# A linear-attention block with an eight-expert layer: the order of the first stage, its bias rows and its weight maxima are changed

**Profiler page.** How to read it: one execution, slowest core, us unless ns; L and a number is a source line. 1 busy time by engine, 2 the same in 40 slices (tenths; PEclk the granted TensorE clock), 3 DMA queues, 4 the chain that set the end, 5 groups by cost and what they waited for, 6 DMA issues and landing times.

```text
span 407.4 us, 8336 instructions
## 1 busy us (share of the span) xinstructions
PE 309.9 (76%) x2455; PEld 239.9 (59%) x2455; DVE 296.0 (73%) x707; ACT 193.3 (47%) x479; POOL 279.8 (69%) x249
## 2 busy tenths in 40 slices
PE   0799696986899895899932478999999999993000
PEld 0588564654666663566721357888788888882000
DVE  3988938877799899599993577777577766773067
ACT  2488505377511510413130436767667777672063
POOL 3469615999945888888767463787787887887600
PEclk9999989898999997999975569999999999999555
DMA  7990000000000000000111042321433322211198
GB/s 204 315 267 2 1 2 1 1 0 2 0 2 0 28 28 26 26 28 27 34 46 52 21 125 68 83 72 49 131 90 92 87 80 81 60 41 53 45 370 249
DMA packets 24064, 29.41 MB, mean 72 GB/s; under 512 B 3819, under 2 KB 18675, under 8 KB 24022
## 3 DMA queue, kind: packets, MB, share of 16 engines
q1 hardware_dynamic: 18582, 18.99, 15.8%
q0 software_dynamic: 4544, 9.38, 7.2%
q10 hardware_dynamic: 896, 0.50, 0.4%
HBM read 16.19 MB, written 12.67 MB: 71 GB/s over the span
## 4 chain that ended last, share of the span: by engine, by line
DVE 27%; issue 22%; PE 21%; POOL 17%; ACT 7%; DMA 4%; SPq 0%; POOLq 0%; DVEq 0%; ACTq 0%
POOL y_rows L504 13%; PE ps L1175 6%; DVE work L839 5%; DVE nd L845 4%; POOL x_rows L468 3%; PE ps L1174 3%; DVE y_s L856 2%; PE ps L1148 2%; DVE wm L747 2%; ACT xs L603 2%; DVE x L1110 2%; DMA x<-in_L_attn_x_dram 2%; DVE qk L742 1%; PE ps L1150 1%; DVE rd L853 1%
## 5 line engine op out<-in xcount | busy, mean ns | idle before, releaser
L504 POOL DMA_INDIRECT y_rows<-kvt,yid x78 | 95.3, 1222 | 30.1 <-issue 21.6
L438 POOL TENSOR_TENSOR kvt<-qk,v 128x1024 f32<-128x1024 f32 x32 | 67.6, 2137 | 28.2 <-PE ps L1179 17.5
L468 POOL DMA_INDIRECT x_rows<-rows,pos_i x64 | 66.2, 1034 | 30.2 <-issue 17.3
L1175 PE MATMUL ps<-kvt,tri 128*128 128x384 f32 (+1 forms) x192 | 71.6, 486 | 10.6 <-DVE work L839 10.6
L669 ACT ACTIVATE wraw<-ps,b1s 128x256 f32<-128x256 f32 x156 | 61.3, 477 | 2.9 <-PE ps L1344 2.3
L1175 PEld LDWEIGHTS ps<-kvt,tri 128*128 128x128 f32 x192 | 38.0, 205 | 31.9 <-issue 16.2
L1058 DVE CAST wraw<-wraw 128x1024 f16<-128x1024 f32 x39 | 27.3, 700 | 34.1 <-ACT wraw L669 32.7
L839 DVE TENSOR_TENSOR work<-ps,qk 128x1152 f32<-128x1152 f32 x32 | 42.3, 1351 | 10.9 <-PE ps L1179 10.7
L1062 DVE TENSOR_TENSOR wraw<-wraw 128x1024 f16<-128x1024 f32 x39 | 47.8, 1225 | 1.3
L1342 PE MATMUL ps<-wraw,w1h 128*128 128x256 f16 x156 | 43.1, 276 | 0.5 <-ACT wraw L654 0.3
L1343 PE MATMUL ps<-wraw,w1h 128*128 128x256 f16 x156 | 43.0, 276 | 0.0
(11 more groups left out here) (211 smaller groups left out, 643.7 us busy)
## 6 DMA issues: line engine op xcount, KB each, us to landing
wraw<-x_rows SPq DMA_DIRECT2D x39, 130.0 KB, 2.3
qk<-y_rows SPq DMA_DIRECT2D x8, 512.0 KB, 6.6
wraw<-in_L_ffn_W_dram SPq DMA_DIRECT2D x1, 2048.0 KB, 12.2
out_dram<-x SPq DMA_DIRECT2D x8, 256.0 KB, 4.4
x<-in_L_attn_x_dram SPq DMA_DIRECT2D x3, 512.0 KB, 10.1
y_rows<-kvt,yid POOLq DMA_INDIRECT x78, 2.4
x_rows<-empty SPq DMA_DIRECT2D x9, 130.0 KB, 4.4
x_rows<-rows,pos_i POOLq DMA_INDIRECT x64, 2.3
```

Of the source, the lines that this page charges most:

```text
L438: nc.gpsimd.tensor_tensor(kvt[:, u % RING, a].rearrange("p (j h i) -> p j h i", j=DH, i=DH), k.unsqueeze(1).broadcast_to([P, DH, H, DH]), ...
L468: nc.gpsimd.indirect_dma_start(out=x_rows, out_offset=bass.IndirectOffsetOnAxis(ap=pos_i[:, c, t:t + 1], axis=0), in_=rows[:, t, :], in_of ...
L504: nc.gpsimd.indirect_dma_start(out=y_rows, in_=ysb[:, n % YG, g], in_offset=None, out_offset=bass.IndirectOffsetOnAxis(ap=yid[:, n, g:g + ...
L1175: nc.tensor.matmul(o, tri[:, :], kv[a][:, cols], start=(a == 0), stop=True)
```

**Starting point.**

| what | value |
|---|---|
| median of 3 runs | 409.15 us (407.8 to 410.81) |
| profiled execution, its own time | 409.2 us |
| span of the profiled execution | 407.4 us |
| PE busy | 309.9 us (76%) |
| DVE busy | 296.0 us (73%) |
| POOL busy | 279.8 us (69%) |
| ACT busy | 193.3 us (47%) |
| mean granted TensorE clock | 0.898 of full speed |

**Computes.**

```python
def attention(x, W_attn, b_attn, W_proj, b_proj):
    q, k, v = split(x @ W_attn + b_attn)          # 128 -> 3 * 128
    q, k = elu(heads(q)) + 1.0, elu(heads(k)) + 1.0
    # scan over the 256 tokens of a sequence
    kv = kv + k[..., :, None] * v[..., None, :]
    ksum = ksum + k
    y = (q @ kv) / (q @ ksum + 1e-6)
    return y @ W_proj + b_proj

def experts(x, W1, b1, W2, b2, Wr, br):
    route = softmax(x @ Wr + br)                  # 8 experts, the top 2 kept
    routed = top2(route) / sum(top2(route))
    out_e = relu(x @ W1[e] + b1[e]) @ W2[e] + b2[e]   # 128 -> 512 -> 128
    return sum(routed[e] * out_e)

x = x + attention(layernorm(x))
x = x + experts(layernorm(x))
```

**Patch.** The three bias pieces are held in three rows (one for each piece), made by five operations over three partitions ahead of the statistics, and the bias matmuls go over three rows, ahead of the wait for the turned input. TensorE turns the identity 14 times before its first input, and ScalarE runs one exp before it, so that its table is loaded. Four small loads move from ScalarE's queue to SyncE's, behind the weights. One weight maximum is taken in unit 3 and in each of the units 6 to 15, and the last five in steps 0 and 1. The scales are formed in steps 2 and 3, casting moves to steps 2 to 5 and the low parts to steps 3 to 6. The first prefix sum waits no more for the maxima.

```diff
-    B_ROWS = 96
+    PIECES = 3
...
+    WARM_TURNS = 14
+    MAX_UNITS = [3, 6, 7, 8, 9, 10, 11, 12, 13, 14, 15]
...
-        bias_qk = sb("bias_qk", [B_ROWS, TPU, 2 * D], BF16)
-        bias_v = sb("bias_v", [B_ROWS, TPU, D], BF16)
+        bias3 = sb("bias3", [PIECES, 3 * D], BF16)
         bproj = sb("bproj", [P, D])
-        ones_b = sb("ones_b", [B_ROWS, P], BF16)
...
+        unit = sb("unit", [P, 1])
+        less = sb("less", [PIECES, 2])
...
                          w2_d.rearrange("e (c p) d -> p e c d", p=P)).then_inc(w2_in, 16)
+            sp.dma_start(b1r[:, :], b1_d.rearrange("e (c p) -> (e c) p", p=P)).then_inc(small_in[5], 16)
+            sp.dma_start(b2r[:, :], b2_d).then_inc(small_in[6], 16)
+            sp.dma_start(wr[:, :], wr_d).then_inc(small_in[3], 16)
+            sp.dma_start(br[:, :], br_d.partition_broadcast(P)).then_inc(small_in[4], 16)
             sp.wait_ge(empty_done, 1)
...
             nc.gpsimd.memset(neghalf[:], -0.5).then_inc(const_done, 1)
             nc.gpsimd.memset(neg1[:], -1.0).then_inc(const_done, 1)
             nc.gpsimd.memset(den_eps[:], DEN_EPS).then_inc(const_done, 1)
-            nc.gpsimd.memset(ones_b[:], 1.0).then_inc(const_done, 1)
-            nc.gpsimd.memset(bias_qk[:], 0.0).then_inc(const_done, 1)
-            nc.gpsimd.memset(bias_v[:], 0.0).then_inc(const_done, 1)
-            pool.wait_ge(pchain, 2)
+            nc.gpsimd.memset(ones3[:], 1.0).then_inc(const_done, 1)
+            nc.gpsimd.memset(less[:], -1.0).then_inc(pchain, 1)
+            pool.wait_ge(pchain, 3)
+            nc.gpsimd.affine_select(out=less[:], in_=less[:], compare_op=ALU.is_ge, fill=0.0, base=-1,
+                                    pattern=[[-1, 2]], channel_multiplier=1).then_inc(const_done, 1)
...
-                if s >= 1:
+                if s >= 3:
                     for n in range(low, min(low + 4, 2 * E)):
                         weights_low(n)
                     low = min(low + 4, 2 * E)
...
-            act.dma_start(bias_in[:, :], bqkv_d.partition_broadcast(B_ROWS)).then_inc(small_in[0], 16)
+            act.dma_start(bias_in[:, :], bqkv_d.partition_broadcast(PIECES)).then_inc(small_in[0], 16)
             act.dma_start(wqkv[:, :], wqkv_d).then_inc(wq_in, 16)
+            act.wait_ge(const_done, 7)
+            nc.scalar.activation(unit[:, :], neg1[:, :], ACT.Exp, bias=neg1[:, :])
             act.dma_start(bproj[:, :], bproj_d.partition_broadcast(P)).then_inc(small_in[1], 16)
             act.dma_start(wproj[:, :], wproj_d).then_inc(small_in[2], 16)
-            act.dma_start(wr[:, :], wr_d).then_inc(small_in[3], 16)
-            act.dma_start(br[:, :], br_d.partition_broadcast(P)).then_inc(small_in[4], 16)
-            act.dma_start(b1r[:, :], b1_d.rearrange("e (c p) -> (e c) p", p=P)).then_inc(small_in[5], 16)
-            act.dma_start(b2r[:, :], b2_d).then_inc(small_in[6], 16)
 
             def norm(u):
...
-            act.wait_ge(const_done, 8)
             for u in range(AHEAD):
                 norm(u)
             for u in range(U):
@@ -630,11 +633,11 @@
...
-                if s == 0:
+                if s == 2:
                     act.wait_ge(scale_done, 1)
                     nc.scalar.activation(b1s[:], b1T[:], ACT.Copy, scale=sc[:, 17:18]).then_inc(b1s_done, 1)
-                if s < E // W_CHUNK:
-                    for e in range(s * W_CHUNK, (s + 1) * W_CHUNK):
+                if 2 <= s < 2 + E // W_CHUNK:
+                    for e in range((s - 2) * W_CHUNK, (s - 1) * W_CHUNK):
                         cast_weights(e)
                 if s - 2 in ended_by:
                     norm_2(ended_by[s - 2])
...
+            dve.wait_ge(small_in[0], 16)
+            dve.wait_ge(const_done, 7)
+            link(nc.vector.tensor_scalar(bias_in[:, 0:2 * D], bias_in[:, 0:2 * D], 1.0, None, ALU.add))
+            link(nc.vector.tensor_copy(bias_high[:, :], bias_in[:, :]))
+            link(nc.vector.scalar_tensor_tensor(out=bias_rest[:, :], in0=bias_high[:, :], scalar=less[:, 0:1], in1=bias_in[:, :],
+                                                op0=ALU.mult, op1=ALU.add))
+            link(nc.vector.tensor_copy(bias_next[:, :], bias_rest[:, :]))
+            nc.vector.scalar_tensor_tensor(out=bias3[:, :], in0=bias_next[:, :], scalar=less[:, 1:2], in1=bias_rest[:, :],
+                                           op0=ALU.mult, op1=ALU.add).then_inc(bias_done, 1)
+
+            def maxima(n0, n1):
...
+            def maxima(n0, n1):
+                for n in range(n0, n1):
+                    dve.wait_ge((w1_in, w2_in)[n // E], 16)
+                    weights_max(n % E, n // E)
+
             for g in range(2):
                 dve.wait_ge(x_in[g], 16)
                 stats(LN_TILES[g], LN_TILES[g + 1])
                 group_moments(g)
 
-            dve.wait_ge(small_in[0], 16)
-            link(nc.vector.tensor_scalar(bias_in[:, 0:2 * D], bias_in[:, 0:2 * D], 1.0, None, ALU.add))
-            link(nc.vector.tensor_copy(bias_high[:, :], bias_in[:, :]))
-            link(nc.vector.tensor_tensor(bias_rest[:, :], bias_in[:, :], bias_high[:, :], ALU.subtract))
-            link(nc.vector.tensor_copy(bias_mid[:, :], bias_rest[:, :]))
-            dve.wait_ge(const_done, 8)
-
...
-            def bias_pieces(out, cols):
-
-                n = cols.stop - cols.start
-                twice = lambda a: a.unsqueeze(1).broadcast_to([1, TPU, n])
-                nc.vector.tensor_copy(out[0:1], twice(bias_high[0:1, cols])).then_inc(bias_done, 1)
-                nc.vector.tensor_copy(out[32:33], twice(bias_mid[32:33, cols])).then_inc(bias_done, 1)
-                nc.vector.tensor_tensor(out[64:65], twice(bias_rest[64:65, cols]), twice(bias_mid[64:65, cols]),
-                                        ALU.subtract).then_inc(bias_done, 1)
-
-            bias_pieces(bias_qk, slice(0, 2 * D))
-            bias_pieces(bias_v, slice(2 * D, 3 * D))
-
-
             copy_xT(0)
+            dve.wait_ge(x_in[2], 16)
+            stats(LN_TILES[2], LN_TILES[2] + 4)
             copy_xT(1)
-            dve.wait_ge(x_in[2], 16)
-            stats(LN_TILES[2], LN_TILES[3])
+            stats(LN_TILES[2] + 4, LN_TILES[3])
             group_moments(2)
             for u in range(U):
...
                 g = 3 + u // 4
@@ -788,16 +787,14 @@
                 if u + 2 < U:
                     copy_xT(u + 2)
                 phi(u)
-                if u >= 8:
-                    w = (u - 8) // 4
-                    dve.wait_ge((w1_in, w2_in)[w], 16)
-                    for e in range((u - 8) % 4 * 2, (u - 8) % 4 * 2 + 2):
-                        weights_max(e, w)
-
-            dve.wait_ge(b1T_out, 1)
-            nc.vector.tensor_reduce(sc[:, 2:3], b1T[:, :], AX.X, ALU.max, apply_absolute_value=True).then_inc(wmax_done, 1)
-            dve.wait_ge(chain, count["chain"])
-            nc.vector.tensor_reduce(sc[:, 0:2], wm[:, :, :], AX.X, ALU.max).then_inc(wmax_done, 1)
+                if u in MAX_UNITS:
+                    maxima(MAX_UNITS.index(u), MAX_UNITS.index(u) + 1)
+
+            def maxima_over_columns():
+                dve.wait_ge(b1T_out, 1)
+                nc.vector.tensor_reduce(sc[:, 2:3], b1T[:, :], AX.X, ALU.max, apply_absolute_value=True).then_inc(wmax_done, 1)
+                dve.wait_ge(chain, count["chain"])
+                nc.vector.tensor_reduce(sc[:, 0:2], wm[:, :, :], AX.X, ALU.max).then_inc(wmax_done, 1)
...
@@ -818,6 +815,8 @@
                 link(nc.vector.tensor_scalar(sc[:, 17:18], sc[:, 16:17], H_TOP, None, ALU.mult))
                 link(nc.vector.tensor_scalar(sc[:, 12:13], sc[:, 17:18], 1.0 / X_SCALE, None, ALU.mult))
                 nc.vector.tensor_copy(sc[:, 18:19], sc[:, 12:13]).then_inc(scale_done, 1)
+
+            def bias_scales():
                 link(nc.vector.tensor_tensor(sc[:, 19:20], sc[:, 17:18], sc[:, 13:14], ALU.mult))
...
-            dve.wait_ge(late_done, 16)
-            maxima_over_partitions()
+            dve.wait_ge(late_done, 15)
+            dve.wait_ge(phi_done, U)
             for s in range(U):
-                for a in range(TPU):
-                    multiply(s, a)
-                    if s == 0 and a == 0:
-                        dve.wait_ge(wall_done, 1)
-                        link(nc.vector.tensor_copy(sc[:, 4:7], ps[:, 6, T + P:T + P + 3]))
+                multiply(s, 0)
+                if s == 0:
+                    maxima(len(MAX_UNITS), len(MAX_UNITS) + 3)
+                if s == 1:
+                    maxima(len(MAX_UNITS) + 3, 2 * E)
+                    maxima_over_columns()
+                multiply(s, 1)
+                if s == 2:
+                    maxima_over_partitions()
                 reduce(s, 0)
+                if s == 2:
+                    dve.wait_ge(wall_done, 1)
+                    link(nc.vector.tensor_copy(sc[:, 4:7], ps[:, 6, T + P:T + P + 3]))
                 reduce(s, 1)
                 if s >= 1:
                     statistics(s - 1)
```

(56 more changed lines are left out.)

**Predicted.** Bounds: TensorE's waits in the opening, VectorE's two maxima in units 8 to 15, the seam; GpSimd sets the later beat. Gains 4 + 2 + 4 + about 3, less 3, make 10 us: 399 us, range 394.5 to 404.5.

**After the run.** The edit cost 1.2% of the run time.

The changed kernel took 413.46 us (median of 10 runs, 412.6 to 415.53), the kernel before 408.41 us (median of 10, 406.68 to 410.81). The ratio is 1.0123 with a 95% interval of 1.0095 to 1.0152: slower by about 5 us. The profiled execution of the changed kernel took 413.39 us.

A forecast was written before the change was run, and what follows sets the result against it.

The forecast's parts named there:

- the 13 us that were to be gained: Gains before losses: 4 (opening) + 2 (units 8 to 15) + 4 (seam) + about 3 us (slack at the first steps).
- what is given back: Second-stage steps 2 to 5: later casts, about 5 us a step, meet second normalisation in 4 and 5; 3 us lost.
- The opening: Before the first qkv: bias work and table load leave the path, TensorE is warmed; 4 of some 5 us kept.
- the beat of units 8 to 15: First stage: one maximum a unit instead of two lets VectorE's 2.11 us fall to TensorE's 1.86; about 2 us.
- The seam: Between last maxima and VectorE's second product: prefix 0 right behind the last q, k, v; gains 4 us.
- 3 us of slack in the first steps: First second-stage steps: 3.7 us of scale arithmetic leave step 0, returning in 2 and 3; casts leave too; about 3 us.
- The wait for W1 in unit 3: First stage, unit 3: its weight maximum can wait for W1, which may land only near 20 us.
- GpSimd as the pace of the later steps: Behind step 5: GpSimd, full with products and scatters (9.3 us a step), sets the beat; the remaining gain reaches the end.
- The way to slower that was named: Steps 3 to 7: casts and low parts beside choice and scatter work stretch them beyond the start's gain; 414 us, slower 0.04.

**Why the prediction was wrong.**

The forecast was 399 us with a range to 404.5 us and a chance of 0.04 for slower; the kernel took 413.46 us against 408.41 us. The gain came as forecast in kind, and was lost in a place that the forecast had named and priced at a quarter. A step is followed here by the start of VectorE's reciprocal in it. Of the 13 us that were to be gained before anything is given back, 11.4 us were there in step 2.

**The main cause: casts ahead of waited-for work in ScalarE's queue.** The scales of the weights come two steps later, so the casts of the last four experts fall into steps 4 and 5 of the second stage. They stand in ScalarE's queue ahead of the second normalisation, which TensorE waits for, and of the next denominator, which VectorE waits for. VectorE stood 7.15 us (2.24 us before) and 4.49 us (none before) at the two denominators. With these casts left out the kernel took 405.82 us, 7.6 us less; with all work done and only these casts put behind the denominator, into a stretch where ScalarE waited for TensorE, it took 405.88 us. The old kernel with the second-stage part of the change alone (maxima, early first prefix, scales, casts and low parts; the old opening) was slower too (411.53 us, ratio 1.006) and showed the same two waits, 7.15 and 4.49 us.

**The step that failed: what is given back.** The prediction said that the casts meet the second normalisation and that step 5 may stretch by 3 us. Steps 5 and 6 stretched by 12.2 us: a lead of 9.3 us in step 4 became a lag of 2.9 us. The two waits of VectorE account for 4.9 + 4.5 us of it. The rest is VectorE's longer wait for the prefix sums: 1.6 us in step 6 (none before), where TensorE could not go on without the normalised rows and then ran at half pace (1.28 us instead of 0.65 us for a pair), and 1.1 us in step 5 (2.37 us, before 1.25), where a first prefix took 3.75 us (3.34 before) and the pair behind it 1.49 us (0.95 before). That last 1.1 us is not the casts': it stands ahead of them, and with the second-stage part alone this wait was 1.26 us. Casts were priced as a sum of work on an engine that is half idle. In an in-order queue the question is what stands behind them: in the old kernel the casts of steps 0 and 3 kept VectorE waiting for nothing, those of steps 1 and 2 for 2.72 and 1.94 us, and ahead of a normalisation all 4.9 us of them counted.

**A second price that the sum left out: VectorE beside GpSimd.** With the casts moved out of the way the kernel took 405.88 us and not 399. Its lead of 8.6 us in step 4 was 3.7 us in step 7. Of these 4.9 us, 3.6 went in steps 6 and 7, where VectorE's operations ran beside a working GpSimd, mostly its low parts of the weights: seven of them took 6.3 us in all, and 2.7 us in the old kernel, where GpSimd stood idle at that point. The overlap is read from the traces; no run moved the low parts alone.

**The opening, forecast at 4 us, and the beat of units 8 to 15, forecast at 2 us.** The start was even better than forecast (first weights matmul at 9.10 us, forecast 10.5, before 14.79), though not at full pace as forecast: the first two pairs took 0.88 and 1.06 us, and 0.70 and 0.60 us from 13.09 us on. But the first phi came only 2.9 us earlier (15.43 and 18.35 us), as VectorE works 2.6 us on statistics and moments of coming units ahead of it (12.50 to 15.11 us), and the last one only 1.8 us earlier (47.46 and 49.27 us). The prediction let TensorE's unit stay at 1.86 us, so it put the change from 96 to 3 rows in the bias matmuls at nothing without a reason. They made a unit 0.29 us longer (2.15 against 1.86 us), and from unit 5 to unit 15 the changed kernel needed 20.6 us, the old one, with two maxima in each of the last eight, 19.3 us. Putting the wait for the turned input back ahead of the bias matmuls, or laying the bias columns out flat, left the unit at 2.15 us (415.65 and, in a single run, 415.71 us); going back to 96 rows, in the kernel with the casts moved, brought the 1.86 us back and 2.3 us of time (403.61 against 405.88 us). The opening alone on top of the old second stage took 408.4 us, no difference from before. That the maxima no longer set the beat was right: with the second-stage part alone, from unit 7 to unit 15 were 14.9 us (16.0 before). In the whole change TensorE's slower unit took their place. Starts of phi in single profiles carry some chance: over the kernels with the new opening the first one started between 15.43 and 16.95 us, and over the two with the old one at 17.47 and 18.35 us.

**The seam, forecast at 4 us, with 3 us of slack in the first steps.** The mechanism was right and the size too small. From the start of the last phi to the first reciprocal the old kernel took 14.7 us and the changed one 9.5 us, 5.3 us less, and step 1 added 2.5 us, since the 3.7 us of scale arithmetic were gone from step 0. Step 2 added 1.8 us, as no casts stood ahead of its denominator (2.72 us of wait in the old kernel). Together 9.6 us where 7 were forecast, which hid that the first stage gave 1.8 us where 6 were forecast. When the second part of the arithmetic came back, step 4 took 2.0 us again.

**The wait for W1 in unit 3.** The prediction said that the maximum in unit 3 can wait for W1, which may land only near 20 us. It cost nothing visible: the maximum ran at 22.41 us right behind phi.

**GpSimd as the pace of the later steps, so that what is left reaches the end.** The second half held. From step 7 to step 15 the lag only moved from 3.3 to 3.7 us, and the end kept it (spans 411.6 and 407.4 us), so what is won or lost before step 7 was carried to the end. With the casts moved, the lead of 3.7 us in step 7 was 3.4 us at the end (spans 404.0 and 407.4 us). That GpSimd sets the pace is not shown: from 130 to 210 us of the old kernel VectorE was busy for 89% of the time, TensorE for 84% and GpSimd for 81%.

**The way to slower that was named** (casts and low parts beside choice and scatter work stretch steps 3 to 7, 414 us) came in its time and in one half of its mechanism: the casts did it, by their place ahead of the normalisation and the denominator, and the low parts added 0.4 us in step 7 (y_s at 1.00 us, before 0.62). The chance of 0.04 for slower was far too small: the warning row, ScalarE going without a gap from the copy of x2 to the denominator of step 5 in the old kernel (107.6 to 112.6 us, with VectorE waiting 2.24 us for it), was in the trace. Work put into that stretch had no slack to use.

Open: the whole change took about 2 us more than its second-stage part alone (413.46 and 411.53 us), of which the profiles show 1.3 us by step 15. Of this, 1.1 us arose in step 5: in both kernels TensorE had stood idle for 3.7 us, and its next six matmuls took 3.75 us in the one and 2.66 us in the other. What let it stay at half pace longer is not shown, and the rest of the 2 us is not separated. Why the 3-row matmul holds up the weight loads is open as well. The turns of the identity and the early table load were not tried one by one.

**What to carry to other kernels.**

Before work is moved to a later place in an in-order engine's queue, find what stands behind it there and who waits for that; an engine at 47% can still have stretches without slack, and the place of 5 us of work can cost all of the 5 us and more. It also moves beside other work: some of VectorE's operations took two to four times as long beside a working GpSimd. A lead won ahead of such a stretch is worth only what is left behind it, so follow one marker (here a reciprocal in each step) through both traces before crediting a gain to the end. And a matmul with fewer rows is not free of side effects: look at whether the weight load behind it still overlaps.

**What the runs showed of the hardware that was not expected.**

- Behind a bias matmul over 3 rows the next weight load (128 rows) waits until it is over: 0.32 us of idle in each unit, and 2.15 us a unit; over 96 rows, with the same columns, the load runs beside it, and a unit takes 1.86 us. The Trainium skill, "TensorE: Matmul & The Clock Gate", section "The mechanism" of Part 3, says that a weight load is pulled ahead of running matmuls when it goes to a row group that does not conflict or to the background buffer. This case's rows only partly agree: the load behind the 96-row matmul overlaps, though by their rows the two share row groups, and the load behind the 3-row matmul does not. The measurement decides.
- Three subtractions of VectorE with a 16-bit operand and output took 1.08 us with GpSimd idle, and 2.00, 3.94 and 4.90 us in three kernels where GpSimd was working. So an earlier VectorE can run into a GpSimd that it had missed before. The Trainium skill, "VectorE: DVE Perf Modes", section "Two Vector instructions with no wait between them", calls VectorE's second read interface to SBUF one that is shared with GpSimd; the rows fit that, but no run here isolates it.
- The 14 turns of the identity ended at 5.5 us and TensorE then idled 2.65 us. The two turns behind the pause took 0.44 us, near the 0.38 us that such a pair takes at the 2.4 GHz level. Then the pace fell: the mean granted clock was 1.00 from 8 to 9 us, 0.74 from 9 to 10 us and 0.50, the 1.2 GHz level, from 10 to 12 us. The first pair of weights matmuls took 0.88 us and the next, at 10.20 us, 1.06 us; from 13 us on the clock was 1.00 and the first pair took 0.70 us. So full pace outlasted the pause and was lost behind it. In the kernel with the casts moved, which has the same opening, the two turns behind the pause took 0.69 us and the first pair of weights matmuls 1.22 us, half pace from the start: the 14 turns did not bring full pace each time.
